# Loading and splitting the second attention's projection weights in the experts' stage ahead of it

## The diff under test

The split weights get a space of their own that spans both stages. The first experts' stage loads the weights in six pieces of 512 KB (three weights, two halves each) into three new stage buffers after its last expert's loads; ScalarE and VectorE split them after their last work for the experts, and pieces four to six are loaded into the buffers as these come free. `heads_b` no longer loads or splits weights, and its waits on them go. The second experts' stage is called as before.

```diff
-def experts(nc, C, T, tag):
+def experts(nc, C, T, tag, ahead=None):
...
+        if ahead:
+            stage = [sp.sb(f"stage{i}", [P, HB * DB]) for i in range(3)]
+            attention_loaded = [sp.sem(f"attention_loaded{i}") for i in range(3)]
+            attention_high, attention_split = sp.sem("attention_high"), sp.sem("attention_split")
...  block.sync, behind the loop over the experts
+            if ahead:
+                for i in range(3 * DK):
+                    if i >= 3:
+                        eng.wait_ge(attention_split, i - 2)
+                    eng.dma_start(stage[i % 3][:], T[("w_q", "w_k", "w_v")[i // DK]].rearrange("(k p) h d -> k p (h d)", p=P)[i % DK]).then_inc(attention_loaded[i % 3], 16)
+                for i in range(3):
+                    eng.wait_ge(attention_loaded[i], 16 * DK)
...  block.scalar, behind its pipeline
+            if ahead:
+                for i in range(3 * DK):
+                    eng.wait_ge(attention_loaded[i % 3], 16 * (i // 3 + 1))
+                    eng.activation(ahead[i // DK][0][:, i % DK, :], stage[i % 3][:], ACT.Copy).then_inc(attention_high, 1)
...  block.vector, behind its pipeline
+            if ahead:
+                for i in range(3 * DK):
+                    eng.wait_ge(attention_high, i + 1)
+                    eng.tensor_tensor(ahead[i // DK][1][:, i % DK, :], stage[i % 3][:], ahead[i // DK][0][:, i % DK, :].bitcast(F32),
+                                      ALU.subtract).then_inc(attention_split, 1)
...  heads_b
-        w = [[sp.sb(f"w{n}_{a}", [P, DK, HB * DB], F32R) for a in ("hi", "lo")] for n in ("q", "k", "v")]
+        w = L.w
-            for i, name in enumerate(("w_q", "w_k", "w_v")):
-                eng.dma_start(stage[i].rearrange("p (k n) -> p k n", k=DK),
-                              T[name].rearrange("(k p) h d -> p k (h d)", p=P)).then_inc(w_loaded[i], 16)
-                if isinstance(x.n, int) and x.n == 0:
-                    eng.wait_ge(w_split, 3)
-            for i in range(3):
-                eng.wait_ge(w_loaded[i], 16)
-                eng.activation(w[i][0][:].rearrange("p k n -> p (k n)"), stage[i], ACT.Copy).then_inc(w_high, 1)
-            for i in range(3):
-                eng.wait_ge(w_high, i + 1)
-                whole = w[i][0][:].rearrange("p k n -> p (k n)").bitcast(F32)
-                eng.tensor_tensor(w[i][1][:].rearrange("p k n -> p (k n)"), stage[i], whole, ALU.subtract).then_inc(w_split, 1)
...  build
-        experts(nc, C, T, "a")
+        with ExitStack() as part:
+            weights = Space(nc, part, "w")
+            L.w = [[weights.sb(f"{n}_{a}", [P, DK, HB * DB], F32R) for a in ("hi", "lo")] for n in ("q", "k", "v")]
+            experts(nc, C, T, "a", L.w)
+            heads_b(nc, C, T, L)
```

More of the change, by code:

```diff
@@ L1399, in heads_b @@
         p_j, p_o = (sp.ps(x, [P, S]) for x in ("p_j", "p_o"))
-        w_loaded = [sp.sem(f"w_loaded{i}") for i in range(3)]
         o_stored = [sp.sem(f"o_stored{i}") for i in range(2)]
-        (w_high, w_split, shapes_filled, shapes_ready, q_psum, k_psum, v_psum, q_high, q_low, k_high, k_low, v_ready,
+        (shapes_filled, shapes_ready, q_psum, k_psum, v_psum, q_high, q_low, k_high, k_low, v_ready,
          s_psum, max_done, exp_done, rec_done, scaled, t_psum, turned_act, turned_dve, o_psum, o_copied) = (
-            sp.sem(x) for x in ("w_high", "w_split", "shapes_filled", "shapes_ready", "q_psum", "k_psum", "v_psum",
+            sp.sem(x) for x in ("shapes_filled", "shapes_ready", "q_psum", "k_psum", "v_psum",
                                 "q_high", "q_low", "k_high", "k_low", "v_ready", "s_psum", "max_done", "exp_done",
@@ L1409, in heads_b @@
         block = stack.enter_context(nc.Block())
-        stage = [pt[i // 2][:].rearrange("p h t s -> p (h t s)")[:, i % 2 * 2048:(i % 2 + 1) * 2048] for i in range(3)]
         NP = B * PAIRS
@@ L1778, in build @@
             mix(nc, C, T, L, "a")
-        experts(nc, C, T, "a")
+        with ExitStack() as part:
[3 more added lines that the diff above has]
+            heads_b(nc, C, T, L)
         with ExitStack() as part:
             space = Space(nc, part, "b")
-            heads_b(nc, C, T, L)
             mix(nc, C, T, L, "b")
```

## The program it belongs to

```python
x = x + attn_a(layernorm(x), ...)
x = x + ffn(layernorm(x), wg, w1, w2, w3, sw1, sw2, sw3)      # 32 experts
x = x + attn_b(layernorm(x), w_q, w_k, w_v, w_o)
x = x + ffn(layernorm(x), wg, w1, w2, w3, sw1, sw2, sw3)

def attn_b(x, w_q, w_k, w_v, w_o):            # x: (8, 512, 256); weights: (256, 16, 64)
    q, k, v = (einsum('BSE,EHK->BSHK', x, w) for w in (w_q, w_k, w_v))
    logits = einsum('BSHK,BMHK->BSHM', q, k) / sqrt(64)
    p = softmax(where(qpos >= mpos, logits, -inf))
    return einsum('BSHK,EHK->BSE', einsum('BSHM,BMHK->BSHK', p, v), w_o)
```

## The kernel as it stood

| what | us |
|---|---|
| time, median of 3 runs (lowest to highest) | 2826.27 (2824.06 to 2828.99) |
| the profiled execution's own time | 2829.98 |
| its span in the profile | 2828.4 |
| TensorE matmul busy, of the span | 2401.3 (85%) |
| VectorE busy | 1660.5 (59%) |
| ScalarE busy | 1340.2 (47%) |
| GpSimd busy | 1284.2 (45%) |
| first and last instruction of the weights' split in `heads_b` | 1207.95 to 1217.32 |
| idle time of TensorE ahead of its first matmul of `heads_b`, at 1220.49 | 40.43 |

### Profiler output for the unedited kernel

The page is one execution under the profiler, slowest core; times in us unless marked ns, Lnnn a source line. Parts: engine busy times, 40 slices in busy tenths (PEclk is TensorE's granted clock), DMA queues, the critical chain, the costliest instruction groups (busy, mean ns, idle before and its releaser), DMA issues. The chain is left out here.

```text
span 2828.4 us, 49900 instructions
## 1 busy us (share of the span) xinstructions
PE 2401.3 (85%) x15468; PEld 1784.1 (63%) x15468; DVE 1660.5 (59%) x3644; ACT 1340.2 (47%) x3212; POOL 1284.2 (45%) x1358
## 2 busy tenths in 40 slices
PE   4799998676499999559999999999978984999993
PEld 2343333444399999536666666667656764999993
DVE  3678887688355555246665665666537772555551
ACT  1367776121155555335655655656611112555551
POOL 0100000256567888723333333333304553778885
PEclk8799999798699999779999999999989996999996
DMA  3123332133468778531111111111134534787775
GB/s 96 53 93 121 105 119 87 71 126 108 158 146 173 177 166 179 77 115 51 55 55 42 51 55 52 45 51 55 55 112 142 162 123 151 161 177 165 169 171 100
DMA packets 214922, 309.17 MB, mean 109 GB/s; under 512 B 19597, under 2 KB 170064, under 8 KB 214633
## 3 DMA queue, kind: packets, MB, share of 16 engines
q1 hardware_dynamic: 144824, 177.43, 20.2%
q0 software_dynamic: 69808, 127.64, 19.8%
q10 hardware_dynamic: 128, 2.10, 0.2%
HBM read 133.84 MB, written 157.19 MB: 103 GB/s over the span
## 5 line engine op out<-in xcount | busy, mean ns | idle before, releaser
L1494 POOL TENSOR_SCALAR hb_pr<-hb_pr,hb_rec 128x128 f32<-128x128 f32 (+3 forms) x512 | 262.4, 529 | 424.6 <-DVE hb_rec L1699 424.5
L1645 ACT ACTIVATE hb_pr<-hb_p_s,hb_nmax 128x128 f32<-128x128 f32 (+3 forms) x512 | 265.0, 524 | 220.2 <-DVE hb_nmax L1695 220.2
L1335 POOL DMA_INDIRECT token_rows<-eb_y,eb_token x160 | 260.1, 1625 | 89.3 <-issue 48.5
L1335 POOL DMA_INDIRECT token_rows<-ea_y,ea_token x160 | 259.9, 1624 | 88.9 <-issue 48.7
L1695 DVE TENSOR_REDUCE hb_nmax<-hb_p_s 128x2 f32<-128x256 f32 (+3 forms) x256 | 204.3, 820 | 12.2 <-issue 5.6
L1577 PE MATMUL hb_p_t<-k_ident,hb_pr 128*128 128x128 f32 x1280 | 179.2, 279 | 29.3 <-POOL hb_pr L1494 20.5
L758 DVE TENSOR_REDUCE ha_nmax<-ha_p_s 128x1 f32<-128x512 f32 x256 | 174.8, 690 | 47.4 <-PE ha_p_s L620 40.6
L696 ACT ACTIVATE ha_pt<-ha_p_t 128x512 f32<-128x512 f32 x256 | 146.5, 598 | 85.5 <-PE ha_p_t L636 83.5
L1577 PEld LDWEIGHTS hb_p_t<-k_ident,hb_pr 128*128 128x128 f32 x1280 | 141.1, 141 | 70.7 <-issue 31.2
L565 POOL DMA_DIRECT2D expert_in<-ha_blank x32 | 28.1, 877 | 332.6 <-ACT ha_pt L696 322.1
L945 POOL DMA_INDIRECT expert_in<-ma_h,ma_index x128 | 127.3, 995 | 78.7 <-DVE ma_index L866 40.2
(11 more groups left out here) (391 smaller groups left out, 6737.5 us busy)
## 6 DMA issues: line engine op xcount, KB each, us to landing
ea_w<-in_L_ffn_w SPq DMA_DIRECT2D x96, 256.0 KB
eb_w<-in_L_ffn_w SPq DMA_DIRECT2D x96, 256.0 KB
expert_in<-ha_blank POOLq DMA_DIRECT2D x32, 722.5 KB, 4.7
ea_xin<-expert_in SPq DMA_DIRECT2D x32, 722.5 KB
expert_in<-hb_blank POOLq DMA_DIRECT2D x32, 722.5 KB, 4.8
eb_xin<-expert_in SPq DMA_DIRECT2D x32, 722.5 KB
heads_b_out<-hb_o SPq DMA_DIRECT2D x64, 256.0 KB, 2.0
mb_oT<-heads_b_out SPq DMA_DIRECT2D x8, 2048.0 KB, 13.6
```

The lines of the kernel that those rows point to most:

```text
L1335: eng.indirect_dma_start(T["xs"], bass.IndirectOffsetOnAxis(ap=token[x.p][:, i:i + 1], axis=0), y[x.p % 2][:, i, :], None, bounds_check=TO ...
L1494: ins = eng.tensor_scalar(pr[x.p % 2][:, h, part], pr[x.p % 2][:, h, part], rec[:, t, h:h + 1], 1.0, ALU.mult, ALU.mult)
L1645: ins = eng.activation(pr[x.p % 2][:, h, part], p_s[t % 2][:, h, 0:(t + 1) * P], ACT.Exp, bias=nmax[:, t, h:h + 1], accum_out=sums[:, t, h ...
```

## On the chip

The edit hardly moved the run time (-0.32%).

| | us |
|---|---|
| before, median of 14 runs (lowest to highest) | 2828.19 (2822.06 to 2832.7) |
| after, median of 14 runs (lowest to highest) | 2818.61 (2812.88 to 2824.72) |
| ratio after to before, 95% interval | 0.9968 (0.9959 to 0.9977) |
| the profiled execution after, its own time and span | 2818.6 and 2817.0 |

The kernel is faster by about 9.1 us by the ratio (0.0032 of 2828.19; 6.5 to 11.6 us by the interval); the two medians lie 9.6 us apart. The three runs known at the time of the prediction had a median of 2826.27; of 14 it is 2828.19. The forecast was a saving of 12.6 us, and the measured median lies 0.6 us above its range.

A forecast was written before the change was run, and what follows sets the result against it. The prediction took a serial chain at the second attention's start, with no engine saturated, to set the pace where the change acts. Sum: 2826.3 - 13.1 + 0.5 = 2813.7 us, range 2809.5 to 2818.

The forecast's parts named there:

- the term of 13.1 us for the saving at the first rstd: Start of the second attention: first rstd begins at about 1205.65 in place of 1218.74, 13.1 us saved.
- the range: Whole kernel: predicted 2813.7 us, in a range of 2809.5 to 2818.
- what follows shifts unchanged: Second attention after the first rstd: transposes, projections at the low clock and scores move earlier, with no change in length.
- the hiding in the drain: End of the first experts' stage: last subtraction at about 1190 to 1192, before GpSimd's row adds land and close it.
- price put on sharing the DMA engines and memory: End of the first experts' stage: loads beside the row adds may lengthen them a little, 0.5 us.
- the drain would close later by what is gained: Reloads and splits delay row adds, first experts' stage closes some 14 us later: about 2827 us; within 0.2% chance 0.06.
- the place of VectorE's instructions alone was the cost: Second attention, posed in follow-up, no chance given: order alone gives the whole gain, first projection at about 15 us.
- the experts' tiles run 2 us slower 48 KB higher: Experts' stages, posed in follow-up, no chance given: tiles placed 48 KB higher in SBUF lengthen a stage about 2 us.

## Looking back

### Why the prediction was right in its mechanism and wrong in its size

**The main cause of the outcome.** At the start of the second attention a serial chain (three weight loads of 1 MB, three copies on ScalarE, three subtractions on VectorE) stood ahead of the first normalisation. The change takes it out, and the new work runs in the drain of the experts' stage, where ScalarE and VectorE are idle and GpSimd still issues row adds. From the opening of the stage (GpSimd's first instruction there) to the first rstd (the factor of the first normalisation, which GpSimd computes) it is 5.41 us in both traces of the changed kernel. With the weights loaded and split in the old place it was 16.42, 16.47 and 16.46 us in three kernels and 18.52 us in the profiled execution of before. So about 11.0 us go away at this point. The kernel became 9.1 us faster (6.5 to 11.6) in the first comparison, of 14 runs each, and 11.0 us (7.1 to 14.7) in a second one, of five new runs against 15. Neither the loads alone moved ahead nor the split alone moved behind the first two normalisations brought that (1.1 and 2.3 us, their intervals below).

**The step that failed: the term of 13.1 us for the saving at the first rstd.** It was read rightly, but from one execution. There 7.29 us passed from the issue of w_q's load to the first copy; in the three other traces with that code it was 5.20, 5.20 and 5.21 us, and in a fourth, where the copies came later, the load landed in 5.1 us. The 2.1 us between were taken for part of the chain that every execution has. Why the loads landed later in that one execution isn't shown. The term measured 11.0 us. With it and 0.6 us for the longer drain (below) the sum is a saving of 10.4 us, inside both intervals; the forecast of 12.6 lies outside the first and inside the second.

**Also wrong: the range.** It went from 2809.5 to 2818, built on a median of three runs (2826.27) that lay 1.9 us under that of 14 (2828.19). Single executions of the kernel before were spread over 10.6 us, 2822.06 to 2832.7. The predicted saving itself would have given 2815.6 from the later median, and five more runs of the changed kernel had a median of 2815.82, inside the range.

**Too simple: "what follows shifts unchanged".** From the first rstd to the first score it took 27.4 us before and 28.7 us after, which reads like 1.2 us given back to TensorE's clock. It is no effect of the change. Five projections run in that stretch, and those at the granted clock of 0.50 (the 1.2 GHz level) cost about 1.3 us more each (matmul pairs of 1.05 in place of 0.62 us). Before the change four of them did, after it five, in a second trace of the changed kernel three, and there the way was 26.1 us; with only an unused block of memory added to the kernel before it was one, and the way was 23.6 us; with only the weights' space moved it was five, and 28.8 us. The Trainium skill, "TensorE: Matmul & The Clock Gate", section "Part 1: The HAM clock gate", says that how many matmuls of the same kernel run at the low clock differs between runs; these traces agree, with five and three of the five projections in the two traces of the changed kernel.

**Right: the hiding in the drain; its price lay largely elsewhere.** The drain is the stretch from the experts' last row load to the opening of the next stage. The last subtraction was put 9.4 to 11.4 us behind ScalarE's last output (1180.57 to 1190 or 1192) and ended 12.1 us behind it (1181.20 to 1193.33), 2.0 us ahead of GpSimd's last issue; ScalarE's wait of 3.69 us for the first reloaded piece made it that late. The price put on sharing the DMA engines and memory was 0.5 us. The drain took 65.3 to 65.8 us in four traces without the work and 65.9, 66.1 and 66.5 us in three with it: 0.6 us by the means. A fourth with it, in which TensorE also ran matmuls without a reader, took 67.4 us. Much of this is GpSimd's time for the row adds: adds that began while a subtraction ran took up to 2.60 us in place of 1.56, and these extras sum to 0.1, 0.7, 0.7 and 1.4 us in the four traces. By time, the kernel with the added work and without the saving was 2.3 us slower (-0.3 to 4.8); a cost beyond 0.6 us is therefore not excluded.

**The rivals.** That the drain would close later by what is gained did not happen here, but in part it did with all 3 MB loaded at once and split in the old place: the drain took 3.0 us longer than before, the first rstd came 4.8 us sooner after the opening than in the three with the loads in the old place, and the kernel was 1.1 us faster (-1.7 to 4.0). That the place of VectorE's instructions alone was the cost fell: with the split behind the first two normalisations the rstd came 5.4 us after the opening, but the first projection had to wait for the split until 25.0 us (15.1 with the change), and the kernel was 2.3 us faster (-1.1 to 5.4). That the experts' tiles run 2 us slower 48 KB higher fell too: with an unused block under both experts' stages the ratio was 1.0002 (0.9993 to 1.0011), at most 3.1 us for the two stages.

### What to carry to other kernels

Work that a later stage needs and that depends on nothing before it belongs in the drain of the stage ahead, on engines that are done there; load it in pieces, since with 3 MB asked for at once one row add waited 3.15 us and the stage opened 3.0 us later, in the one trace of it. Before a saving is read off one trace, look whether its longest wait, here a DMA landing, is the same where the same code appears in another trace: 2.1 of 13.1 us were that execution's alone. And where single executions are spread over 10 us, a median of three is itself uncertain by some 2 us, which the range has to hold.

### What the runs showed of the hardware

- GpSimd's small selects (64x64) took 0.23 to 0.25 us alone and 2.27 to 2.31 us when they began beside a VectorE subtraction of two SBUF operands that took 2.29 to 2.32 us. Row adds that began while such a subtraction ran took longer by about what was left of it: 2.22, 2.25 and 2.60 us in place of 1.56 with 0.79, 0.81 and 1.17 us left. Adds that were already running when a subtraction began took 1.56 to 1.57 us. The Trainium skill, "SBUF — State Buffer", section "SBUF: two separate sides", calls the port pair that VectorE and GpSimd share an exclusive lock, which whichever starts first holds for the whole instruction; the selects agree, each ending with the subtraction beside it. The row adds agree in one direction only: a subtraction that began while one ran took its usual 1.22 to 1.25 us.
- TensorE's granted clock had been raised by matmuls without a reader; with a pause of 4.33 us between two groups of four transposes it was low again. A group took 0.63 us ahead of the pause and 1.12 us behind it, and the granted clock was 0.85 from 1213 to 1219 and 0.50 from 1219 to 1225.
- The experts' loop, the same instructions each time, took 378.6 to 381.7 us from its first to its last row load over 18 passes in nine traces, with steps at varying experts.
